# A decoder layer: q/k terms placed straight into joint stacks, row maxima written into the turned tile, work moved from VectorE to GpSimd and ScalarE, constant products on TensorE

**Trace summary.** How to read it: one execution, slowest core, us unless ns; L and a number is a source line. 1 busy time by engine, 2 the same in 40 slices (tenths; PEclk the granted TensorE clock), 3 DMA queues, 4 the chain that set the end, 5 groups by cost and what they waited for, 6 DMA issues and landing times.

```text
span 264.0 us, 4013 instructions
## 1 busy us (share of the span) xinstructions
PE 202.1 (77%) x1508; PEld 163.5 (62%) x1508; DVE 163.5 (62%) x338; ACT 110.0 (42%) x165; POOL 98.9 (37%) x93
## 2 busy tenths in 40 slices
PE   0488917723776679889859998999898698778993
PEld 0488806412453357455548788868687687678993
DVE  1742696623537976677967679885487835473344
ACT  5154022402305519754423957548953053411320
POOL 4421000000397949042051337384054671653301
PEclk9999977555667555555977999999999999999998
DMA  6146995654996152041000001101000001000101
GB/s 219 69 139 161 276 282 157 196 152 135 328 206 226 47 152 59 28 127 60 5 2 0 4 0 25 43 5 42 0 2 1 1 2 40 0 2 0 40 2 40
DMA packets 17219, 21.63 MB, mean 82 GB/s; under 512 B 2096, under 2 KB 14896, under 8 KB 17200
## 3 DMA queue, kind: packets, MB, share of 16 engines
q1 hardware_dynamic: 16656, 20.85, 27.7%
q10 hardware_dynamic: 544, 0.52, 0.6%
HBM read 15.86 MB, written 5.24 MB: 80 GB/s over the span
## 4 chain that ended last, share of the span: by engine, by line
PE 52%; DVE 19%; issue 8%; POOL 7%; ACT 6%; SPq 4%; DMA 3%; POOLq 0%; DVEq 0%; ACTq 0%
PE ffn_ps L993 13%; PE pv_ps L1074 6%; PE mlp_ps L993 5%; PE score_ps L1031 5%; PE mlp_ps L1099 4%; POOL x L466 4%; DVE rowmax L822 4%; PE turned_ps L1031 3%; PE mlp_ps L1143 3%; ACT probs L607 2%; SPq L349 2%; PE mlp_ps L1094 2%; PE turned_ps L993 2%; DVE hidden L938 2%; PE score_ps L1115 2%
## 5 line engine op out<-in xcount | busy, mean ns | idle before, releaser
L822 DVE TENSOR_REDUCE rowmax<-score_ps 128x4 f32<-128x1024 f32 x32 | 39.0, 1218 | 22.0 <-PE score_ps L1031 21.8
L607 ACT ACTIVATE probs<-turned_ps 128x1024 f32<-128x1024 f32 x32 | 32.8, 1024 | 42.2 <-PE turned_ps L1031 38.3
L1031 PE MATMUL score_ps<-k_stack,q_stack 48*128 48x256 f32 x128 | 25.7, 416 | 20.2 <-issue 7.5
L1031 PEld LDWEIGHTS score_ps<-k_stack,q_stack 48*128 48x128 f32 x128 | 16.3, 250 | 30.1 <-issue 14.1
L993 PE MATMUL ffn_ps<-x2t_hi,w_hi 128*128 128x256 f32 x100 | 31.3, 313 | 4.1 <-DVE hidden L938 2.3
L993 PE MATMUL ffn_ps<-x2t_lo,w_hi 128*128 128x256 f32 x100 | 28.7, 287 | 0.0
L993 PE MATMUL ffn_ps<-x2t_hi,w_lo 128*128 128x256 f32 x100 | 28.6, 286 | 0.0
L485 POOL TENSOR_TENSOR w_sum<-w_raw 128x1024 f32<-128x1024 f32 x4 | 9.5, 2388 | 49.7 <-DMA had_sb<-in_hadamard 49.7
L1074 PE MATMUL pv_ps<-probs,v_ext 128*32 128x256 f32 x256 | 24.0, 509 | 3.6 <-ACT shift_rows L651 2.0
L993 PEld LDWEIGHTS ffn_ps<-x2t_hi,w_hi 128*128 128x128 f32 x100 | 19.4, 194 | 7.1 <-DVE hidden L938 3.7
L451 POOL TENSOR_TENSOR rstd<-vareps,minus_half 128x2 f32<-128x2 f32 (+1 forms) x13 | 9.0, 690 | 37.8 <-DVE vareps L766 24.3
(11 more groups left out here) (164 smaller groups left out, 544.1 us busy)
## 6 DMA issues: line engine op xcount, KB each, us to landing
qk_scratch<-terms SPq DMA_DIRECT2D x32, 128.0 KB, 2.2
q_stack<-qk_scratch SPq DMA_DIRECT2D x16, 128.0 KB, 3.3
k_stack<-qk_scratch SPq DMA_DIRECT2D x16, 128.0 KB, 3.0
w_raw<-in_w_gate_up SPq DMA_DIRECT2D x4, 512.0 KB, 4.4
q_stack<-qk_scratch SPq DMA_DIRECT2D x16, 64.0 KB, 3.2
k_stack<-qk_scratch SPq DMA_DIRECT2D x16, 64.0 KB, 3.1
side_t<-in_side_cols SPq DMA_DIRECT2D x1, 1024.0 KB, 6.1
w_raw<-in_w_down SPq DMA_DIRECT2D x1, 1024.0 KB, 5.3
```

Source lines behind the costliest of these rows:

```text
L607: nc.scalar.activation(probs[:, n % RING], turned_ps[:].rearrange("p (i n) -> p i n", i=2), ACT.Exp, scale=SCALE).then_inc(exp_done, 1)
L822: nc.vector.tensor_reduce(out=rowmax[:, b % 2, h:h + 2, :], in_=score_ps[:].rearrange("p (h t n) -> p h t n", h=2, t=TT), axis=AX.X, op=AL ...
L1031: return nc.tensor.matmul(dst[:, o:o + S], stationary[rows, b % 2, hf, h // 2, t * P:(t + 1) * P], moving[rows, b % 2, hf, h // 2, :], sta ...
```

**Old kernel.**

| what | value |
|---|---|
| time, median of 3 runs | 264.5 us (264.09 to 264.93) |
| the profiled execution's own time | 265.78 us |
| span of its profile | 264.0 us |
| mean granted TensorE clock | 0.834 |
| TensorE (PE) busy | 202.1 us (77%) |
| VectorE (DVE) busy | 163.5 us (62%) |
| ScalarE (ACT) busy | 110.0 us (42%) |
| GpSimd (POOL) busy | 98.9 us (37%) |
| chain that ended last | PE 52%, DVE 19%, issue 8%, POOL 7%, ACT 6%, SP queue 4%, DMA 3% |
| ScalarE rescale of a 128x256 tile | 0.446 us each |
| VectorE's negated copy of the row maxima, 40 to 240 us | 14 instructions, 4.0 us |
| SyncE's issue of one stack load (the chain, 31.75 us) | 0.59 us |

**Computes.**

```python
def _L0_attn_ref(x, w_q, w_k, w_v, w_o):        # 16 heads of 16, S = D = 256, B = 4
    q = (x @ w_q.T).reshape(B, S, H, Hd)        # k and v alike
    scores = jnp.einsum('bqhd,bkhd->bhqk', q, k) * scale
    p = jax.nn.softmax(scores, axis=-1)
    o = jnp.einsum('bhqk,bkhd->bqhd', p, v).reshape(B, S, D)
    return o @ w_o.T
# _L0_xattn_ref: a gated MLP whose two linear layers are SmoothQuant int8, per batch its own weights
# _L0_ffn_ref: out = (fwht(silu(x W1^T) * (x W3^T))) W2^T, 1024 wide
x = _layernorm(x + _L0_attn_ref(x, L0_attn_w_q, L0_attn_w_k, L0_attn_w_v, L0_attn_w_o), axis=-1)
x = _layernorm(x + _L0_xattn_ref(x, fside_BxS2xS2_0, ctx_1024), axis=-1)
x = _layernorm(x + _L0_ffn_ref(x, L0_ffn_W1, L0_ffn_W2, L0_ffn_W3), axis=-1)
```

**Modification.** The two stacks become one with a slot for each operand. For the first four chunks the terms are copied from SBUF straight into the stack; for the others the scratch in DRAM is written in one transfer and read in eight. The one-hot rows are filled on ScalarE instead of GpSimd. The reduction of a score pair writes its maxima into the tile that is turned, and the negation moves into ScalarE's copy. The division of the attention values by their sums, and the residual add before the second LayerNorm, run on GpSimd. The LayerNorms of all three stages but for the last batch's third are applied on ScalarE as scale and bias, with a small product for the bias on GpSimd. The subtraction of the rounding constant is one instruction on ScalarE for both halves. TensorE gets 14 products on zeros ahead of its first projection, and 20 times two products of the identity with itself at set ticks. Scores and turned scores have lists of their own instead of a fixed lag of 5, and all ticks are new.

```diff
-        q_stack = sb("q_stack", [P, 2, 2, HG, S], f32r)
-        k_stack = sb("k_stack", [P, 2, 2, HG, S], f32r)
+        stack = sb("stack", [P, 2, 2, HG, 2, S], f32r)
...
-            def write_term(c, term, made):
-                sp.wait_ge(made, c + 1)
-                for e in range(2):
-                    sp.dma_start(scratch[c, e, :, term], terms[:, c % 3, term, e, :].bitcast(f32)).then_inc(chunk_written[c], 16)
-
-            def load_stacks(c):
+            def free_stack(c):
 
                 b, hf = divmod(c, 2)
-                sp.wait_ge(chunk_written[c], 64)
                 if b < 2:
                     sp.wait_ge(onehot_made, b + 1)
                 else:
                     sp.wait_ge(turned_done, 4 * (c - 4) + 4)
+
+            def put(c, i, block, e, slots):
+
+                b, hf = divmod(c, 2)
+                rows = slice(ROW * i + HD * block, ROW * i + HD * (block + 1))
+                if c < DIRECT:
+                    src = terms[HD * HG * i:HD * HG * (i + 1), c % 3, slots, :].bitcast(f32)
+                else:
+                    src = scratch[c - DIRECT, i, :, :, slots, :]
+                sp.dma_start(stack[rows, b % 2, hf, :, e, :].bitcast(f32), src).then_inc(stacks_loaded[b % 2][hf], 16)
+
+            def place_high(c):
+
+                if c < DIRECT:
+                    sp.wait_ge(term_hi, c + 1)
+                else:
+                    sp.wait_ge(chunk_written[c - DIRECT], 16)
+                free_stack(c)
                 for i in range(2):
-                    q, k = (scratch[c, e, HD * i:HD * (i + 1)].rearrange("d t g s -> d t (g s)") for e in range(2))
-                    first = ROW * i
-                    for stack, src, low in ((q_stack, q[:, 0:1, :].broadcast_to([HD, 2, HG * S]), q[:, 1]),
-                                            (k_stack, k, k[:, 0])):
-                        sp.dma_start(stack[first:first + 2 * HD, b % 2, hf].bitcast(f32), src).then_inc(stacks_loaded[b % 2][hf], 16)
-                        sp.dma_start(stack[first + 2 * HD:first + DATA, b % 2, hf].bitcast(f32), low) \
-                            .then_inc(stacks_loaded[b % 2][hf], 16)
+                    put(c, i, 0, 0, 0)
+                    put(c, i, 0, 1, 3)
+
+            def place_low(c):
+
+                if c < DIRECT:
+                    sp.wait_ge(term_lo, c + 1)
+                else:
+                    sp.wait_ge(chunk_written[c - DIRECT], 16)
+                free_stack(c)
+                for i in range(2):
+                    put(c, i, 1, slice(0, 2), slice(0, 2))
+                    put(c, i, 2, slice(0, 2), slice(2, 4))
+
+            def write_chunk(c):
+                sp.wait_ge(term_lo, c + 1)
+                sp.dma_start(scratch[c - DIRECT].rearrange("i d g t s -> (i d g) (t s)"),
+                             terms[:, c % 3].rearrange("p t s -> p (t s)").bitcast(f32)) \
+                    .then_inc(chunk_written[c - DIRECT], 16)
 
...
+            def scale_mean(rsqrt_made, neg_made, value, negated, rs, dst, done):
+
+                pool.wait_ge(rsqrt_made, value)
+                pool.wait_ge(neg_made, value)
+                nc.gpsimd.tensor_tensor(dst, negated, rs, ALU.mult).then_inc(done, 1)
...
+                for g in turns("pair", t):
+                    pool.wait_ge(rec_made, g + 1)
+                    if g >= 4 and g % 2 == 0:
+                        pool.wait_ge(heads_done, g // 2 - 1)
+                    nc.gpsimd.tensor_tensor(o_pair[g // 2 % 2][:, :, g % 2, :], o_turn[g % 2][:, :, 0:HD],
+                                            o_rec[g % 2][:, :, None].broadcast_to([P, S // 32, HD]),
+                                            ALU.mult).then_inc(paired, 1)
+                for b in due("pre_add", t):
+                    e = b % 2
+                    pool.wait_ge(dequant, b + 1)
+                    nc.gpsimd.tensor_tensor(mid[e][:], mid[e][:], x1[e][:], ALU.add).then_inc(pre2, 1)
...
+            def fill_onehot(i):
+                if i == 0:
+                    act.wait_ge(row_loaded, 32)
+                nc.scalar.activation(stack[:, i, :, :, 1, :], head_row[:, None, :, None].broadcast_to([P, 2, HG, S]),
+                                     ACT.Copy).then_inc(onehot_made, 1)
+
+            def apply_norm(src, rs, off, dst, done):
+                for k in range(TT):
+                    last = nc.scalar.activation(dst[:, k, :], src[:, k, :], ACT.Identity, bias=off[:, k:k + 1],
+                                                scale=rs[:, k:k + 1])
+                last.then_inc(done, 1)
...
+            def drop_constant(b, wrounded, xrounded, width, made):
+
+                e = b % 2
+                act.wait_ge(wrounded, b + 1)
+                act.wait_ge(xrounded, b + 1)
+                nc.scalar.activation(quant[e][:, :, 0:width], scaled[e][:, :, 0:width], ACT.Copy,
                                      bias=-ROUND).then_inc(made, 1)
...
 
             def row_maxima(n):
 
-                b, h = divmod(2 * n, H)
+                c, g = divmod(n, HG)
+                if n == 0:
+                    dve.wait_ge(shift_zeroed, 1)
+                if g == 0 and c >= 2:
+                    dve.wait_ge(shift_turned, c - 1)
                 dve.wait_ge(scores_done, n + 1)
-                nc.vector.tensor_reduce(out=rowmax[:, b % 2, h:h + 2, :],
+                nc.vector.tensor_reduce(out=shift[:, c % 2].rearrange("p t (i r) -> p i t r", r=ROW)[:, :, :, DATA + g],
                                         in_=score_ps[:].rearrange("p (h t n) -> p h t n", h=2, t=TT),
                                         axis=AX.X, op=ALU.max).then_inc(max_done, 1)
-                if (h + 2) % HH == 0:
-
-                    i = 2 * b + h // HH
-                    dve.wait_ge(max_done, n + 1)
-                    if i:
-                        dve.wait_ge(shift_turned, i)
-                    heads = rowmax[:, b % 2, h // HH * HH:h // HH * HH + HH, :].rearrange("p (g i) t -> p t i g", i=2)
-                    if i == 0:
-                        dve.wait_ge(shift_zeroed, 1)
-                    for t in range(TT):
-                        last = nc.vector.tensor_scalar(
-                            shift[:, t, :].rearrange("p (i r) -> p i r", r=ROW)[:, :, DATA:DEEP], heads[:, t], -1.0,
-                            None, ALU.mult)
-                    last.then_inc(shift_made, 1)
-
-            def merge_heads(g):
-
-                b, hg = divmod(g, NG)
+
+            def turn_values(g):
+
                 dve.wait_ge(pv_done, g + 1)
-                if g:
-                    dve.wait_ge(paired, g)
-                if hg % 2 == 0 and g:
-                    dve.wait_ge(heads_done, g // 2)
-                nc.vector.transpose(o_turn[:].rearrange("p c r -> p (c r)"), pv_ps[:, 0:S]).then_inc(pv_read, 1)
+                if g >= 2:
+                    dve.wait_ge(paired, g - 1)
+                nc.vector.transpose(o_turn[g % 2][:].rearrange("p c r -> p (c r)"), pv_ps[:, 0:S]).then_inc(pv_read, 1)
                 dve.wait_ge(pv_read, g + 1)
-                then(nc.vector.reciprocal(o_rec[:], o_turn[:, :, HD]))
-                nc.vector.tensor_tensor(o_pair[:, :, hg % 2, :], o_turn[:, :, 0:HD],
-                                        o_rec[:, :, None].broadcast_to([P, S // 32, HD]), ALU.mult).then_inc(paired, 1)
-                if hg % 2 == 0:
-                    return
+                nc.vector.reciprocal(o_rec[g % 2][:], o_turn[g % 2][:, :, HD]).then_inc(rec_made, 1)
+
+            def turn_heads(i):
+
+                b, half_ = divmod(i, NG // 2)
+                dve.wait_ge(paired, 2 * (i + 1))
                 if b:
                     dve.wait_ge(proj_done, b)
-                dve.wait_ge(paired, g + 1)
-                nc.vector.transpose(o_heads[:, hg // 2, :], o_pair[:].rearrange("p c e d -> p (c e d)")) \
+                nc.vector.transpose(o_heads[:, half_, :], o_pair[i % 2][:].rearrange("p c e d -> p (c e d)")) \
                     .then_inc(heads_done, 1)
...
+            pe.wait_ge(shift_zeroed, 1)
+            for _i in range(WARM):
+                nc.tensor.matmul(pv_ps[:, S:S + P], shift[:, 0, 0, :], shift[:, 0, 1, :], start=True, stop=True)
...
+            def keep_busy():
+
+                if issued["turn"]:
+                    pe.wait_ge(shift_read, issued["turn"])
+                if issued["pv"]:
+                    pe.wait_ge(pv_read, issued["pv"])
+                for _i in range(2):
+                    nc.tensor.matmul(pv_ps[:, S:S + P], ident[:], ident[:], start=True, stop=True)
...
+            "apply2": (70, 100, 123, 138),
...
+            "pre_add": (29, 46, 58, 65),
...
+            "score": (3, 6, 8, 10, 12, 15, 18, 21, 25, 29, 33, 35, 39, 43, 47, 50, 54, 57, 60, 64, 67, 70, 73, 78, 81, 83, 86, 89, 98, 103, 116, 119),
...
+            "turned": (26, 28, 30, 32, 36, 38, 41, 44, 49, 52, 55, 58, 61, 63, 65, 69, 74, 77, 79, 84, 90, 102, 107, 110, 115, 117, 120, 122, 131, 135, 143, 146),
...
```

(158 more changed lines are left out.)

233 lines of the change are left out of this document (65 added, 168 removed), and 15 rows, old and new, of the table STEPS.

**Forecast.** Limits in turn: DMA issue order on SyncE until about 40 us, VectorE and a low-clock TensorE from 80 to 140 us, then a nearly solid TensorE. Sum: 264.5 - 8.5 - 5 - 4 + 3 = 250 us, range 238 to 260.

**Outcome.** New time over old: 0.9078, so faster.

| | before | after |
|---|---|---|
| time, median | 264.36 us (264.09 to 264.93, 4 runs) | 239.94 us (238.59 to 241.75, 4 runs) |
| ratio, 95% interval | | 0.9078 [0.9015, 0.9142] |
| span of the profiled execution | 264.0 us | 238.5 us |
| mean granted TensorE clock | 0.834 | 0.905 |
| TensorE busy | 202.1 us | 207.5 us, 19.5 of them constant products (14.3 late ones, 5.2 early ones) |

Executions of one changed kernel spread by 1.5 to 7 us, and where some of them were over 1.5% longer than the shortest, at a lower granted clock, the text gives both groups and rests its prices on the shorter one.

The account below looks back on a forecast made before the run.

Parts of the forecast that it names:

- minus 8.5 us for the transfers: Filling the q/k stacks: 8 transfers a chunk instead of 12, four chunks without DRAM round trip; 8 to 9 us less.
- minus 5 for VectorE: VectorE loses 21.0 of its 163.5 us of work, mostly hidden beside TensorE; a quarter counted, 5 us less.
- minus 4 for the second apply: Second LayerNorm's apply leaves GpSimd's 2.5 us per batch in the chain for ScalarE; 1 us per batch, 4 us less.
- plus 3 for the added work: Residual add on GpSimd, more handoffs, and filler products on TensorE in a clock-limited stretch; 3 us more.
- a clock that stays up: TensorE's clock staying up longer could give more; none of it was counted.
- The row from which the forecast took its limit: Profile window, 100 to 120 us: TensorE busy 17.91 of 20 us at clock 0.50, VectorE 13.70; read as shared limit.
- the forecast's strongest way to a slower kernel: New order delays weight folding and first feed-forward beyond attention, fillers and applies hold up exponentials; 268 us, slower given 0.09.
- little to win behind 140 us: After 140 us TensorE is at full clock and nearly solid, so little can be won; no separate size given.

**Why the prediction was right, and which of its terms were not.**

The forecast was 250 us with a range of 238 to 260, a sum of minus 8.5 us for the transfers, minus 5 for VectorE, minus 4 for the second apply, plus 3 for the added work. The kernel took 239.94 us against 264.36, so direction and range held, and the gain was 24.4 us instead of 14.5. The measured time lies 2 us inside the lower end of the range, and no term of the sum stands for the 10 us by which it was short: that they fell inside owes as much to the width of the range as to the sum.

**The main cause** is elementwise work leaving VectorE and GpSimd. With the pairing, the residual add and the three applies put back, the changed kernel took 250.39 us, 10.5 of the 24.4 us, at a granted clock no lower than that of the kernel after (0.924 against 0.905 in the profiles). The forecast had 9 for it (5 and 4) less a part of the 3, and it had the two mechanisms: the second apply really stands in the chain at 2.5 us a batch, and VectorE is on the path until the first batch ends. With only the second and third applies back on GpSimd the kernel took 243.6 us in its shorter executions (245.8 at the median of all), with only VectorE's work back 245.7 (247.8). The first of these costs 3.3 us behind batch 0's end and nothing ahead of it; VectorE's work, put back on top of it, costs 5.6 us ahead of that point and 1 us behind. So the two terms were about right in size as well (5 against 5.8, 4 against 3.7 by the shorter executions), although an apply takes ScalarE 1.2 us and not 0.9. What the forecast missed on GpSimd is the third apply: it is on nobody's path, but it stands in a queue worked through in order ahead of the next batch's square root (2.43 us ahead of a root of 0.55 us in the chain). How much of the 3.3 us is this one's was not measured apart.

**The constant products had the wrong sign, and the clock had no term.** The forecast counted the products within the plus 3, as filler in a stretch limited by the clock, and took nothing for a clock that stays up. Without them the changed kernel took 240.9 us in one execution and 245.6 to 247.9 us in three, against 237.0 to 241.8 us in eight executions with them. So they cost nothing, and give between 1 and 6 us; the runs are too few to say more. The clock did stay up more: 0.905 to 0.940 on the mean of an execution where it was 0.822 to 0.878 before, and 0.842 again with the three groups of parts taken back. The products aren't the whole of that, since the one short execution without them ran at 0.919. How much time the higher clock gave by itself isn't shown. The row from which the forecast took its limit (100 to 120 us, 0.50 granted, 17.91 of 20 us busy) shows the lower of two levels: from 60 to 75 us of the kernel after, cut into half microseconds, the clock stands at 0.50 up to 63.0 us and at 1.00 from 63.5 us on. The Trainium skill, "TensorE: Matmul & The Clock Gate", section "What's actually happening", has the engine run at 1.2 or at 2.4 GHz and nothing between, and the trace agrees.

**The transfers were probably sized too high.** Minus 8.5 us was taken for fewer issues and no round trip through DRAM. With all chunks through DRAM, but in one write each, the kernel took 244.79 us, so the direct copies give 4.9 us. The saving from fewer issues (9 a chunk instead of 12 even through DRAM) has no run of its own; it is among what stays below and is worth half a per cent together. A direct copy of 128 KB lands 6.7 us after its issue, longer than the 2.2 us of the old write or the 3.3 us of the old load, and the first row maxima come 6.4 us earlier, not 8 or 9.

**The new order by itself is worth next to nothing.** With the constant products left out, the work moved back and all chunks sent through DRAM, the kernel took 262.74 us, 0.9953 [0.9913, 0.9992] of the one before. What stays in it is the new order with the joint stack, the single write a chunk, the maxima written straight into the turned tile and a few smaller steps. Its attention ends 22 us earlier and its first feed-forward starts 7 us later. So the forecast's strongest way to a slower kernel, that the new order would delay the feed-forward, was there and was outweighed. The forecast also had little to win behind 140 us; in the profiles 6.4 of the 25.5 us are won behind batch 0's end at 159 us.

**Neither of the two parts tried in the old order pays there.** The second and third applies moved to ScalarE in the kernel before: 263.16 us, 1.003 [0.9986, 1.0073]. Constant products in the kernel before: 265.42 us, 1.011 [1.0063, 1.0157]. The old kernel had other waits in the same stretch: once TensorE stood idle for 6.74 us until SyncE's queue had placed the row maxima. That such waits swallow what a part saves is likely and not tested by a run of its own. The three groups of parts, priced one at a time from the new kernel, give 16.4 to 21.4 us and together 22.8, so they add up in part at least, and the rest, up to 6 us, is worth something only jointly. VectorE's relief and the direct copies were not tried in the old order. A sum of terms taken from the old trace, as the forecast's was, has no place for either effect.

**What to carry to other kernels.**

Price the parts of a joint change from the new kernel by taking them back one at a time, and from the old one by adding them: where the two disagree (3.7 us or more against nothing here, for the same applies) the rest of the kernel decides what a part is worth. Try constant products on TensorE in the kernel that is meant to have them: they gave 1 to 6 us in the changed kernel and cost 1% in the old one, where TensorE once stood idle for 6.7 us on a wait that they did not end. On an engine that takes its steps in order, look also at what nobody waits for, if something on the path stands behind it. And look at single executions before a median: two of these kernels fell into groups 4 us apart.

**What the runs showed of the hardware.**

VectorE can stand still inside an instruction while GpSimd runs one. In the kernel before, VectorE's timeline (start, duration, what):

```profile
85.46 1.67 DVE L781 SCALAR_TENSOR_TENSOR ratio<-amax,inv_side 128x2 f32<-128x2 f32 x1
...
88.30 2.06 DVE L835 TENSOR_SCALAR shift<-rowmax 128x8 f32<-128x8 f32 x2
...
90.98 1.73 DVE L851 TENSOR_TENSOR o_pair<-o_turn,o_rec 128x128 f32<-128x128 f32 x1
```

and GpSimd's at the same time:

```profile
82.42 4.69 POOL L485 TENSOR_TENSOR w_sum<-w_raw 128x1024 f32<-128x1024 f32 x2
...
87.89 2.37 POOL L472 TENSOR_TENSOR w_lo<-w_raw,w_hi 128x1024 fp32r<-128x1024 f32 x1
90.21 4.84 POOL L493 TENSOR_TENSOR w_sum_lo<-w_sum,w_sum_hi 128x1024 fp32r<-128x1024 f32 x2
```

Two elements a partition took 1.67 us, where the same instruction took 161 ns in the median, and all three end within 0.1 us of the end of a GpSimd instruction (87.1, 90.3, and 92.6 us, half way through the last group). The pairing took 291 ns at its shortest and in the median, and 1727 ns at its longest; the residual add between 691 and 1758 ns; the small negated copy of the maxima, which has one operand in SBUF, 168 ns in the median and 1982 at its longest. The reductions and transposes beside them, which read PSUM, kept their usual 1.2 and 0.44 us. The Trainium skill, "GPSIMD Engine Reference", section "1. Specifications", says that GpSimd shares its SBUF interfaces with VectorE and that VectorE's instructions with two SBUF inputs are among those that conflict. The pairing, the add and the small ratio agree. In the three instructions shown the stall lasted until the other engine's instruction ended. So part of the time that the change took off VectorE was never arithmetic: the pairing's 506 ns on average stood against 291 ns undisturbed.

A transfer from SBUF to SBUF with 1 to 2 KB pieces was the slowest of the three ways to fill a stack: 6.7 us to landing for 128 KB in the kernel after, against 4.4 us for the same 128 KB read from DRAM there. The copies differ in their pieces and in what else was in flight, so the source alone isn't shown to be the reason. From 20 to 30 us of the kernel after the DMA engines were busy all the time and moved only 130 GB/s.
